# Attention with the exponentials ahead of the query squares, and a mask written by ScalarE

**Trace summary.** How to read it: one execution, slowest core, us unless ns; L and a number is a source line. 1 busy time by engine, 2 the same in 40 slices (tenths; PEclk the granted TensorE clock), 3 DMA queues, 4 the chain that set the end, 5 groups by cost and what they waited for, 6 DMA issues and landing times. The chain is left out here.

```text
span 664.9 us, 13749 instructions
## 1 busy us (share of the span) xinstructions
PE 589.6 (89%) x4376; PEld 405.9 (61%) x4376; DVE 543.0 (82%) x984; ACT 415.0 (62%) x1547; POOL 467.2 (70%) x432
## 2 busy tenths in 40 slices
PE   3869899778999999999999999999998787887893
PEld 1335656546777777777776777777777544554561
DVE  5885554567888888988888888888897599999997
ACT  3423344566787777777777787787777364555542
POOL 2998200779788888888888888888886256575750
PEclk9989999999999999999999999999999999989896
DMA  8899700011001001001001001100000000000001
GB/s 299 180 166 128 96 0 1 0 26 25 10 17 25 8 16 24 8 16 24 8 16 24 8 16 24 23 6 18 16 0 17 3 7 1 1 32 0 33 1 63
DMA packets 26600, 22.97 MB, mean 35 GB/s; under 512 B 16336, under 2 KB 21712, under 8 KB 26448
## 3 DMA queue, kind: packets, MB, share of 16 engines
q1 hardware_dynamic: 23696, 14.27, 8.3%
q0 software_dynamic: 2880, 8.39, 8.2%
HBM read 22.92 MB, written 2.10 MB: 38 GB/s over the span
## 5 line engine op out<-in xcount | busy, mean ns | idle before, releaser
L952 POOL TENSOR_TENSOR pr<-pr,rden 128x512 f32<-128x512 f32 x64 | 66.7, 1042 | 51.8 <-DVE rden L860 51.8
L617 PE MATMUL outb<-wo,cT 128*128 128x256 f16 x768 | 94.5, 273 | 2.5 <-DVE cT L824 2.3
L757 ACT ACTIVATE sq<-proj 128x128 bf16<-128x128 f32 x256 | 67.4, 278 | 45.3 <-PE proj L602 45.3
L602 PE MATMUL proj<-wq,xnT 128*128 128x512 f16 x384 | 93.5, 379 | 0.6 <-PEq L274 0.6
L770 ACT ACTIVATE pr<-score_k,nmax 128x128 f32<-128x128 f32 x256 | 91.8, 392 | 3.0 <-DVE nmax L834 3.0
L617 PEld LDWEIGHTS outb<-wo,cT 128*128 128x128 f16 x768 | 73.9, 98 | 23.6 <-DVE cT L824 8.9
L941 POOL TENSOR_TENSOR m<-m,l1xn 128x512 f32<-128x512 f32 x64 | 81.4, 1271 | 1.9 <-DVE l1xn L813 1.9
L944 POOL TENSOR_TENSOR m<-m,ss 128x512 f32<-128x512 f32 x64 | 66.6, 1041 | 5.0
L750 ACT ACTIVATE qT<-turn_q 128x512 f16<-128x512 f32 x64 | 38.2, 597 | 43.5 <-PE turn_q L673 43.5
L942 POOL TENSOR_TENSOR ss<-ss,mhalf 128x4 f32<-128x4 f32 x64 | 65.2, 1019 | 0.0
L770 ACT ACTIVATION_READ_ACCUMULATOR pr<-score_k,nmax 128x1 f32 x256 | 59.4, 232 | 0.0
(11 more groups left out here) (160 smaller groups left out, 1449.0 us busy)
## 6 DMA issues: line engine op xcount, KB each, us to landing
vwin<-vown SPq DMA_DIRECT2D x32, 128.0 KB, 2.3
x_sb<-in_x SPq DMA_DIRECT2D x4, 512.0 KB, 8.6
wq<-in_wq POOLq DMA_DIRECT2D x4, 512.0 KB, 7.6
wo<-in_wo POOLq DMA_DIRECT2D x4, 512.0 KB, 10.4
wf<-in_wf POOLq DMA_DIRECT2D x4, 512.0 KB, 13.4
kT<-kT SPq DMA_DIRECT2D x14, 128.0 KB, 2.6
x<-x_sb SPq DMA_DIRECT2D x3, 512.0 KB, 2.9
gu_raw<-in_wgu SPq DMA_DIRECT2D x2, 704.0 KB, 6.4
```

The lines of the kernel that those rows point to most:

```text
L602: mm = e.matmul(bk[:, :], k.xnT[:, xs, kd, tokens(u)], w[:, ws, kd, cols], start=(kd == 0 and i == 0), stop=(kd == KD - 1 and i == 2))
L617: mm = e.matmul(out_b[u.b][:, 0:D], cT[:, cs, h].rearrange("p w q -> p (w q)"), k.wo[:, ws, u.g * G + h, :], start=(u.g == 0 and h == 0 an ...
L757: r = nc.scalar.activation(sq[:, u.par, h], bk[:, h * DH:(h + 1) * DH], ACT.Square, accum_out=ss[:, u.g, h:h + 1])
L952: nc.gpsimd.tensor_tensor(pr[:, u.g], pr[:, u.g], rden[:, u.g].unsqueeze(2).broadcast_to([P, 4, P]), ALU.mult).then_inc(normed, 1)
```

**Starting point.**

| what | value |
|---|---|
| median of 3 runs | 663.33 us (662.65 to 666.48) |
| profiled execution, its own time | 666.71 us |
| its span in the profile | 664.9 us |
| TensorE (PE) busy | 589.6 us (89%) |
| VectorE (DVE) busy | 543.0 us (82%) |
| GpSimd (POOL) busy | 467.2 us (70%) |
| ScalarE (ACT) busy | 415.0 us (62%) |
| attention at its steady pace, 200 to 460 us | PE 253.0, DVE 225.3, POOL 224.1, ACT 200.2 us busy of 260.0 |

**Task.**

```python
q = (x @ Wq.T).reshape(B, T, H, Dh).transpose(0, 2, 1, 3)      # k, v alike with 4 heads
q = _rms_norm(q, qn_w)                                         # q * rsqrt(mean(q*q) + 1e-6) * (1 + w)
k = _rms_norm(k, kn_w)
q = q * cos + _rotate_half(q) * sin                            # k alike
q = q * Dh ** (-0.5)
scores = jnp.einsum('bhgtd,bhkd->bhgtk', q.reshape(B, Hkv, G, T, Dh), k)
mask = (dist >= 0) & (dist <= WINDOW)                          # WINDOW = 64
scores = jnp.where(mask[None, None, None], scores, jnp.finfo(jnp.float32).min)
att = jax.nn.softmax(scores, axis=-1)
ctx = jnp.einsum('bhgtk,bhkd->bhgtd', att, v)
out = ctx.reshape(B, H, T, Dh).transpose(0, 2, 1, 3).reshape(B, T, H * Dh)
s = out @ Wo.T
```

**Modification.** The query squares move behind the exponentials on ScalarE and wait for the rotation (`q_rot`) instead of the projection; the rotation on VectorE waits for the projection itself, and TensorE waits for the squares (`q_sq`) before it overwrites a projection bank. The epsilon is added to the sums of squares one step later, at the head of VectorE's step, and GpSimd waits for it (`q_eps`) between its sum and its power. The mask product leaves TensorE for every unit but the first: after the exponentials of a unit, ScalarE copies the mask into the score bank for the next one.

```diff
+PROJ, SUMS, TURN, SCORE, TURNP, CTX, OUTP, GATE = 0, 1, 2, 3, 6, 7, 8, 8
 # TensorE
-                        if not (isinstance(u.n, int) and u.n == 0):
-                            e.wait_ge(exped, u.n)
-                        at = (u.j + (TPB - 1)) // TPB * (2 * P)
-                        e.matmul(score_b[...], k.identb[:, :], k.mask[:, bass.ds(at, 2 * P)]..., start=True, stop=False, ...)
+                        if isinstance(u.n, int) and u.n == 0:
+                            e.matmul(score_b[...], k.identb[:, :], k.mask[:, 0:2 * P]..., start=True, stop=False, ...)
+                        else:
+                            e.wait_ge(masked, u.n)
...
-                            e.wait_ge(q_rot, u.n - 1)        # and the other waits before a projection
+                            e.wait_ge(q_sq, u.n - 1)
 # ScalarE
+                def mask(at):
+                    nc.scalar.activation(score_b[:, :].rearrange("p (w r c) -> p w r c", w=2, r=2),
+                                         k.mask[:, bass.ds(at, 2 * P)].rearrange("p (w c) -> p w c", w=2).unsqueeze(2).broadcast_to([P, 2, 2, P]),
+                                         ACT.Copy).then_inc(masked, 1)
...
-                    u = unit(j, l, PROJ, part)               # ahead of KEYS and SCORE
-                    if u:
-                        s.wait_ge(q_proj, u.n + 1)
-                        ... four Square activations ... then_inc(q_sq, 1)
...
                         ex.then_inc(exped, 1)
+                        if u.m * 2 + u.par == UNITS - 1:
+                            if part != "last":
+                                s.wait_ge(table_set, 2)
+                                s.wait_ge(exped, u.n + 1)
+                                mask(2 * P)
+                        else:
+                            s.wait_ge(table_set, 2)
+                            s.wait_ge(exped, u.n + 1)
+                            mask((u.j + (TPB - 1)) // TPB * (2 * P))
+                    u = unit(j, l, PROJ, part)               # behind SCORE
+                    if u:
+                        s.wait_ge(q_rot, u.n + 1)
+                        ... four Square activations ... then_inc(q_sq, 1)
 # VectorE
+                    u = unit(j, l, SUMS, part)               # first in the step
+                    if u:
+                        v.wait_ge(q_sq, u.n + 1)
+                        nc.vector.tensor_scalar(ss[:, u.g], ss[:, u.g], DH * RMS_EPS, None, ALU.add).then_inc(q_eps, 1)
...
-                        v.wait_ge(q_sq, u.n + 1)
-                        nc.vector.tensor_scalar(ss[:, u.g], ss[:, u.g], DH * RMS_EPS, None, ALU.add)
+                        v.wait_ge(q_proj, u.n + 1)
 # GpSimd, normalise(..., ready=None)
                     nc.gpsimd.tensor_tensor(first, first, second, ALU.add).then_inc(chain, 1)
+                    if ready:
+                        p.wait_ge(ready, n + 1)
                     nc.gpsimd.tensor_tensor(sums, sums, k.mhalf[:, 0:G], ALU.pow).then_inc(chain, 1)
```

More of the change, by code:

```diff
@@ L63, in __init__ @@
         self.n = j * (B * HKV) + (b * HKV + g)
+        self.m = (b * HKV + g) // 2
 class Tile:
@@ L508 @@
 UNITS = B * HKV
-PROJ, TURN, SCORE, TURNP, CTX, OUTP, GATE = 0, 2, 3, 6, 7, 8, 8
+PROJ, SUMS, TURN, SCORE, TURNP, CTX, OUTP, GATE = 0, 1, 2, 3, 6, 7, 8, 8
 NORM = 1
@@ L546, in attention_block @@
         q_proj, k_proj, v_proj = (sem(s) for s in ("q_proj", "k_proj", "v_proj"))
-        q_sq, k_sq, q_rot, k_rot, x_added = (sem(s) for s in ("q_sq", "k_sq", "q_rot", "k_rot", "x_added"))
+        q_sq, k_sq, q_eps, q_rot, k_rot, x_added = (sem(s) for s in ("q_sq", "k_sq", "q_eps", "q_rot", "k_rot", "x_added"))
         k_window, v_window = ([sem(f"{x}_window{b}") for b in range(B)] for x in "kv")
@@ L554, in attention_block @@
         down_done, fo_done, g0_done, table_set = (sem(s) for s in ("down_done", "fo_done", "g0_done", "table_set"))
-        ctx_done, c_hi, c_lo, out_done, gated, zeroed = (
-            sem(s) for s in ("ctx_done", "c_hi", "c_lo", "out_done", "gated", "zeroed"))
+        ctx_done, c_hi, c_lo, out_done, gated, zeroed, masked = (
+            sem(s) for s in ("ctx_done", "c_hi", "c_lo", "out_done", "gated", "zeroed", "masked"))
         def unit(j, l, lag, part):
@@ L653, in steps @@
                                 e.wait_ge(k_window[u.b], u.j * 16)
-                        if not (isinstance(u.n, int) and u.n == 0):
-                            e.wait_ge(exped, u.n)
-                        at = (u.j + (TPB - 1)) // TPB * (2 * P)
-                        e.matmul(score_b[:, :].rearrange("p (w r c) -> p w r c", w=2, r=2), k.identb[:, :],
-                                 k.mask[:, bass.ds(at, 2 * P)].rearrange("p (w c) -> p w c", w=2).unsqueeze(2).broadcast_to([P, 2, 2, P]),
-                                 start=True, stop=False, skip_group_check=True)
+                        if isinstance(u.n, int) and u.n == 0:
+                            e.matmul(score_b[:, :].rearrange("p (w r c) -> p w r c", w=2, r=2), k.identb[:, :],
+                                     k.mask[:, 0:2 * P].rearrange("p (w c) -> p w c", w=2).unsqueeze(2).broadcast_to([P, 2, 2, P]),
+                                     start=True, stop=False, skip_group_check=True)
+                        else:
+                            e.wait_ge(masked, u.n)
                         for w in range(2):
@@ L680, in steps @@
                         elif u.g == 3:
-                            e.wait_ge(q_rot, u.n - 1)
+                            e.wait_ge(q_sq, u.n - 1)
                         elif not (isinstance(u.n, int) and u.n == 0):
-                            e.wait_ge(q_rot, u.n)
+                            e.wait_ge(q_sq, u.n)
                         project(e, u, k.wq, slice(u.g * QW, (u.g + 1) * QW), proj_b[1 if u.g == 2 else 0]).then_inc(q_proj, 1)
@@ L701, in steps @@
                     if t:
-                        e.wait_ge(q_rot, t.tile * HKV + 3)
+                        e.wait_ge(q_sq, t.tile * HKV + 3)
                         project(e, t, k.wkv, slice(HKV * DH, 2 * HKV * DH), proj_b[1]).then_inc(v_proj, 1)
@@ L714, in steps @@
                     if part == "last" and l == NORM + 3:
-                        e.wait_ge(q_rot, TPB * UNITS)
+                        e.wait_ge(q_sq, TPB * UNITS)
                         e.wait_ge(v_lo, TPB * B)
@@ L750, in steps @@
                         nc.scalar.activation(qT[:, HI], turn_view, ACT.Copy).then_inc(q_hi, 1)
-                    u = unit(j, l, PROJ, part)
-                    if u:
-                        s.wait_ge(q_proj, u.n + 1)
[L755 to L758, removed]
                     t = own(j, l, KEYS, part)
@@ L772, in steps @@
                         ex.then_inc(exped, 1)
+                        if u.m * 2 + u.par == UNITS - 1:
[10 more added lines that the diff above has]
+                        s.wait_ge(q_rot, u.n + 1)
+                        bk = proj_b[1 if u.g == 2 else 0]
+                        for h in range(G):
+                            r = nc.scalar.activation(sq[:, u.par, h], bk[:, h * DH:(h + 1) * DH], ACT.Square, accum_out=ss[:, u.g, h:h + 1])
+                        r.then_inc(q_sq, 1)
                     t = own(j, l, 0, part)
@@ L937, in _, with normalise @@
                     nc.gpsimd.memset(vown[:, b, 1], 0.0).then_inc(x_added, 1)
-                def normalise(first, second, sums, chain, n, done):
+                def normalise(first, second, sums, chain, n, done, ready=None):
                     nc.gpsimd.tensor_tensor(first, first, second, ALU.add).then_inc(chain, 1)
+                    if ready:
+                        p.wait_ge(ready, n + 1)
                     nc.gpsimd.tensor_tensor(sums, sums, k.mhalf[:, 0:G], ALU.pow).then_inc(chain, 1)
@@ L957, in steps @@
                         p.wait_ge(q_rot, u.n + 1)
-                        normalise(m1[:, u.g], m2[:, u.par], ss[:, u.g], q_chain, u.n, q_ready)
+                        normalise(m1[:, u.g], m2[:, u.par], ss[:, u.g], q_chain, u.n, q_ready, q_eps)
                     t = own(j, l, 0, part)
```

**Predicted.** It took a once-per-unit ring of ScalarE and VectorE to bound the changed kernel, leaving TensorE's savings idle. Some 2.9 us more per four units, about 15 groups, made +43 us: 706 us expected, range 684 to 724.

**After the run.** The edit cost 8.2% of the run time.

The kernel takes 718.95 us (median of 4 runs, 718.14 to 720.2) against 663.56 us before: a ratio of 1.082, 95% interval 1.078 to 1.085, or 55.4 us more. The profiled execution spans 718.4 us.

The account below looks back on a forecast made before the run.

Parts of the forecast that it names:

- plain step: Step without key or value work: from maximum to maximum 5.85 us after the change, 1.2 us more than before.
- the ring: ScalarE and VectorE, once per unit: maximum, exponentials, mask, squares, two copies, remainder; 5.85 us in a plain step.
- The other side: TensorE stays the bound, saves 0.2 to 0.38 us of mask in 64 units: about 645 us; faster given 0.10.
- the step with the values: Mask and squares on ScalarE delay the value copy: about 1.5 us more.
- the step with the key transposes: ScalarE's key copy no longer stands behind the squares: this step gains about 0.15 us.
- the key step: Step projecting and rotating keys: about 0.4 us more, since the squares had already waited for the projection there.
- the count: Some 2.9 us lost per four units, about 15 such groups with a partial first and last round: +43 us.

**Why the prediction was right, and which step of it failed.**

**The main cause.** The change puts ScalarE's mask and query squares between the exponentials and the copies, into a ring that ScalarE and VectorE close once per unit (a tile of 128 tokens with one key head, one step of the pipeline): row maximum, exponentials, mask, squares, context copy, then VectorE's remainders (low halves) of context and probabilities, next maximum. A plain step, one without work on keys or values, went from 4.62 to 5.70 us, four units from 24.26 to 27.69 us on average, the kernel from 663.6 to 719.0 us. Runs showed that the squares in this place are the larger part. With the four squares of each unit left out the changed kernel took 678.2 us, 40.8 us less. With the same squares moved behind the probability copy, and the epsilon moved with them, it took 686.9 us, 32.1 us less. The new order alone, with the mask back on TensorE, still took 706.2 us. The mask on ScalarE alone, in the old order, took 699.9 us. The two parts cost 41.7 and 35.4 us apart and 55.4 us together, each against the kernel before measured beside it.

**Right: the ring, not TensorE, sets the pace after the change.** The prediction expected slower by 43 us (706 us, 684 to 724) and a plain step of 5.85 us; measured were 55.4 us and 5.70 us. One link of its ring is another in the trace: it counted ScalarE's probability copy, and what stands there is VectorE's remainder of the context, with that copy beside it. Both are about 0.6 us, so the sum came out all the same, by luck in this link. The other side, that the time falls to 645 us since TensorE loses its mask product, did not come: with the mask alone moved to ScalarE that product was gone and the time rose by 35 us. TensorE's busy time in the steady stretch fell from 253 to 222 us of 260. What set the pace before the change was not tested.

**Right in kind: value and plain steps.** Expected were 1.5 us more in the step with the values and 1.2 us more in the plain one; they grew by 1.26 and 1.08 us on average.

**Wrong: the step with the key transposes.** In this step ScalarE also copies the transposed keys, ahead of the exponentials. The prediction let it gain about 0.15 us, because this key copy no longer stands behind the squares; it lost 0.99 us (6.41 to 7.40 us). These are the exponentials and the context copy of this step before; its maxima start at 322.00 and 328.41:

```profile
324.06 0.40 ACT L770 ACTIVATE pr<-score_k,nmax 128x128 f32<-128x128 f32 x1
...
325.43 0.65 ACT L740 ACTIVATE cT<-ctxb 128x512 f16<-128x512 f32 x1
```

The gain at its head is there, and larger than expected: the exponentials began 1.50 us after the start of the maximum (320.20 after 318.70) and not 2.06 us. But from the exponentials to the next maximum it took 5.90 us instead of 4.35. Two things were left without a price in this step. Mask and squares stand behind its exponentials too: its context copy began 3.38 us after them instead of 1.37. And the epsilon, an addition at the head of VectorE's step, took 1.25 us there, as it ran beside a sum of GpSimd and ended with it. With the epsilon left out this step came down to 6.72 us and the kernel to 703.0 us: 15.9 us of the loss hang on it.

**Wrong: the key step.** The step that projects and rotates keys was to grow by 0.4 us; it grew by 0.08 us on average (7.65 to 7.73 us). Mask and squares did cost there: from the maximum to ScalarE's work on the keys it took 3.35 us before (309.68 to 313.03) and 3.85 us after (305.36 to 309.21). But the epsilon of the keys gave it back: before, it took 0.76 us (from 314.25), beside a product of GpSimd, and after 0.17 us (from 310.40), when GpSimd stood idle waiting for the query epsilon.

**Mis-sized: the count, and luck in the total.** 2.9 us times about 15 groups of four made 43 us. Four units lost 3.43 us on average, and 55.4 / 3.43 is 16.2 groups, where 64 units make 16: the first and last rounds pay as well. From the first maximum to the last the traces take 378.5 us before and 431.8 us after. The total still fell into the range partly by luck: the step with the key transposes was 1.14 us worse than predicted, and the three others were each 0.1 to 0.3 us better.

**Misses behind the prediction.** Placing the epsilon later in VectorE's step was expected to save 13 us and cost 6 us (725.0 us), as GpSimd's power waits for it and passed the delay on to the keys. Moving the squares behind the probability copy was expected to reach 665 us and reached 686.9 us: squares that late hold the projection bank, and a ring through TensorE of 5.64 us took over. The squares also wait for the rotation now, and no run took that wait away alone. In the trace after the change ScalarE stood waiting for it for 1.7 us of 260 us; with the mask back on TensorE that was 18.9 us.

**What to carry to other kernels.**

When two engines pass a unit back and forth in program order, add up one full turn of that ring, operation by operation, and compare it with the time per unit; here 5.85 us of such a sum said more than a TensorE that was 97% busy. Work moved to an engine with idle time is free only where that idle time lies. In the plain step before, the squares ran beside the maximum, which ended at 318.05, and the exponentials followed at 318.09:

```profile
318.09 0.37 ACT L770 ACTIVATE pr<-score_k,nmax 128x128 f32<-128x128 f32 x1
```

Between exponentials and copies the same squares cost the plain step 0.95 us (5.70 us with them, 4.75 us without). Before moving a small operation, list who waits for its result in every kind of step: at the head of the step the epsilon made VectorE wait for the squares, and later in the step it made GpSimd wait.

**What the runs showed of the hardware.**

The addition of the epsilon, on VectorE with 128x4 numbers in SBUF, takes 0.16 us when GpSimd is idle. Begun beside a sum or product of GpSimd it lasts until that ends, but beside GpSimd's power it does not. From the timeline of the kernel before:

```profile
305.35 1.02 POOL L942 TENSOR_TENSOR ss<-ss,mhalf 128x4 f32<-128x4 f32 x1
...
305.50 0.17 DVE L851 TENSOR_SCALAR ss<-ss 128x4 f32<-128x4 f32 x1
...
311.77 0.73 POOL L969 TENSOR_TENSOR x_sb<-x_sb,pair 128x256 f32 x1
311.82 0.71 DVE L851 TENSOR_SCALAR ss<-ss 128x4 f32<-128x4 f32 x1 [0.87 <-ACT sq L757]
```

The addition beside the 0.73 us of GpSimd's sum ends with it (312.53 against 312.50), the one inside the power's 1.02 us does not wait. From 195 to 465 us all 65 such additions of the two kernels, before and after, that began beside a sum or product ended 0.02 to 0.03 us after it, and the 11 beside a power took 0.17 us. The Trainium skill, in "SBUF — State Buffer", section "SBUF: two separate sides", says that VectorE in a two-port mode and GpSimd take a shared pair of ports as an exclusive lock, held for the whole instruction. The sums and products of these traces agree (1.25 us beside a sum of 1.27 us). The power, recorded with 1.02 us on 128x4 numbers, does not hold VectorE (0.17 us), and there the measurement decides; the recorded spans of GpSimd are rough, so how long the power really works is open.
